# Float32 self-attention of 16 heads: two pairs of PSUM banks for the scores by query, two single banks for the transposed scores, four banks for the projections

## The diff under test

The scores by query get two pairs of banks, 0-1 and 4-5, used in turn, and each tile waits for the maximum of the tile two before it. The transposed scores get banks 2 and 3, one for each half of 512 queries; each half is followed by an exponential of its own (128 x 512), and the half of the next step waits for it. The tiles by query are spread over steps 4 to 12 (two in each of steps 5 to 11), the first of a step between the two halves. The four projections go to banks 7, 0, 1 and 4, the value and output projections to 2, 3, 6 and 7. The sums of exponentials are taken in steps 3 and 6, their inverses in steps 3 to 5 and 13 to 14, and the maxima are transposed in step 13. The number of matmuls is the same.

```diff
--- before
+++ after
@@ -281,14 +281,16 @@
         ROW = [slice(64, 65), slice(0, 1)]
         N_G = 128
         VW = [QS[1][0], QS[1][1], KH[1][0], KH[1][1]]
-        NAT_B = (4, 5, 7, 9, 11, 13)
+        U_B = (7, 0, 1, 4)
+        F_B = (7, 6, 3, 2)
+        V_B = (2, 3, 6, 7)
 
         def maxima_at(t):
 
             first = [0]
-            for x in range(4, 14):
-                first.append(first[-1] + 1 + (x in NAT_B))
-            return range(first[t - 4], first[t - 3]) if 4 <= t < 14 else range(0)
+            for x in range(4, 13):
+                first.append(first[-1] + 1 + (5 <= x < 12))
+            return range(first[t - 4], first[t - 3]) if 4 <= t < 13 else range(0)
 
         def pe_l0(e):
             def turned(b):
@@ -299,7 +301,7 @@
                     if i >= 2:
                         e.wait_ge(s["t_xl"], 4 * b + i - 1)
                     elif b:
-                        e.wait_ge(s["a_exp"], N_G)
+                        e.wait_ge(s["a_max"], N_G)
                     for j in range(2):
                         for k in range(2):
                             t = e.transpose(PS[:, 4 + i % 2, k * 256 + j * 128:k * 256 + (j + 1) * 128],
@@ -315,19 +317,17 @@
                     t = mm3(e, PS[:, bk, :], (a_wh[:, wk], a_wl[:, wk]), (a_xh[:, k, cs], a_xl[:, k, cs]), k == 0, k == 1)
                 t.then_inc(s["a_pj"], 1)
 
-            def natural(n, m, ahead):
-                i, a = m // 2, m % 2
-                bk = 6 if ahead and m % 2 else 0
+            def natural(n, m):
+                i, a, bk = m // 2, m % 2, 4 * (m % 2)
                 if m == 0:
                     e.wait_ge(s["a_low"], 4 * n + 3)
                     e.wait_ge(s["a_cp"], 64 * (n + 1))
                     if n:
                         e.wait_ge(s["a_mhd"], n)
-                        e.wait_ge(s["a_nz"], 2 * ((n - 1) // 8 * 8))
-                if m == 8:
+                if m == 1:
                     e.wait_ge(s["a_low"], 4 * n + 4)
-                if 16 * n + m > ahead:
-                    e.wait_ge(s["a_max"], 16 * n + m - ahead)
+                if m >= 2:
+                    e.wait_ge(s["a_max"], 16 * n + m - 1)
                 for half in range(2):
                     t = mm(e, PS[:, bk + half, :], QS[n % 2][a][:, i * 128:(i + 1) * 128],
                            KH[n % 2][a][:, half * 512:half * 512 + 512], True, True)
@@ -340,7 +340,7 @@
             def weigh(g):
                 n, k = g // 16, g % 8
                 h = 2 * (n % 8) + (g % 16) // 8
-                e.wait_ge(s["a_exp"], g + 1)
+                e.wait_ge(s["a_exp"], 2 * g + 2)
                 if k == 0:
                     e.wait_ge(s["a_z"], 2 * (g // 8))
                 for q in range(2):
@@ -357,13 +357,13 @@
 
             def first_pair(n, b):
                 e.wait_ge(s["a_z"], 32 * b)
-                for u, bk in enumerate((7, 6, 3, 2)):
+                for u, bk in enumerate(F_B):
                     proj(n, u, bk)
 
             def project(b):
                 e.wait_ge(s["a_nz"], 16 * (b + 1))
                 e.wait_ge(s["a_wo"], 16 * (b + 1))
-                e.wait_ge(s["a_exp"], N_G * (b + 1))
+                e.wait_ge(s["a_exp"], 2 * N_G * (b + 1))
                 if b == 0:
                     e.wait_ge(s["a_low"], 36)
                     e.wait_ge(s["t_xl"], 8)
@@ -392,11 +392,11 @@
                     else:
                         e.wait_ge(s["a_low"], 4)
                     for k in range(2):
-                        t = mm3(e, PS[:, 2 + v % 4, 0:256], (a_xh[:, k, js], a_xl[:, k, js]), (w[:, 0, k, :], w[:, 1, k, :]),
+                        t = mm3(e, PS[:, V_B[v % 4], 0:256], (a_xh[:, k, js], a_xl[:, k, js]), (w[:, 0, k, :], w[:, 1, k, :]),
                                 k == 0, k == 1)
                     t.then_inc(s["a_vp"], 1)
                     if v % 3 != 1 and m < 16:
-                        natural(n0, m, 1)
+                        natural(n0, m)
                         m += 1
                     if v == 25:
                         rows_turned(n0)
@@ -404,47 +404,42 @@
                     g, n, t = N_G * b + x, n0 + x // 16, x % 16
                     nxt = n + 1 < n0 + 8
                     a, k = t // 8, t % 8
+                    if x == 0:
+                        e.wait_ge(s["a_ve"], 32 * (b + 1))
+                        e.wait_ge(s["a_zero"], 12)
                     if nxt and t == 0:
                         if n > n0:
                             e.wait_ge(s["a_nz"], 2 * (n - 1))
                         proj(n + 1, 0, 7)
-                    if x == 0:
-                        e.wait_ge(s["a_ve"], 32 * (b + 1))
-                        e.wait_ge(s["a_zero"], 12)
-                    elif x >= 2:
-                        e.wait_ge(s["a_exp"], g - 1)
-                    ks = slice(k * 128, (k + 1) * 128)
-                    for w, x_ in ((KH, QS), (KL, QM)):
-                        if w is KL and t == 0:
+                    ks, ms = slice(k * 128, (k + 1) * 128), list(maxima_at(t)) if nxt else []
+                    for half in range(2):
+                        if x:
+                            e.wait_ge(s["a_exp"], 2 * g - 1 + half)
+                        cs = slice(half * 512, half * 512 + 512)
+                        mm(e, PS[:, 2 + half, :], KH[n % 2][a][:, ks], QS[n % 2][a][:, cs], True, False)
+                        if t == 0:
                             e.wait_ge(s[f"row{n % 2}"], 32 * (n // 2 + 1))
-                        for half in range(2):
-                            ins = mm(e, PS[:, 2 + 2 * (g % 2) + half, :], w[n % 2][a][:, ks],
-                                     x_[n % 2][a][:, half * 512:half * 512 + 512], w is KH, w is KL)
-                    ins.then_inc(s["a_s"], 1)
-                    ms = list(maxima_at(t)) if nxt else []
-                    if ms:
-                        natural(n + 1, ms[0], 0)
-                    if nxt and t == 14:
+                        mm(e, PS[:, 2 + half, :], KL[n % 2][a][:, ks], QM[n % 2][a][:, cs], False, True).then_inc(s["a_s"], 1)
+                        if ms and half == 0:
+                            natural(n + 1, ms[0])
+                    if nxt and t == 13:
                         rows_turned(n + 1)
                     if x % 2 and x >= 3:
                         weigh(g - 3)
                         weigh(g - 2)
                     if nxt and 1 <= t < 4:
-                        if t == 3:
+                        e.wait_ge(s["a_mhd"], n + 1)
+                        proj(n + 1, t, U_B[t])
+                    if x >= 16 and t in (3, 6):
+                        if t == 6:
+                            e.wait_ge(s["a_nz"], 2 * (n - 1) + 1)
+                        elif nxt:
                             e.wait_ge(s["a_low"], 4 * (n + 1) + 1)
                         else:
-                            e.wait_ge(s["a_mhd"], n + 1)
-                        proj(n + 1, t, (7, 0, 1, 7)[t])
-                    if x >= 16 and t in (5, 10):
-                        if t == 10:
-                            e.wait_ge(s["a_nz"], 2 * (n - 1) + 1)
-                        elif nxt:
-                            e.wait_ge(s["a_low"], 4 * (n + 1) + 4)
-                        else:
                             e.wait_ge(s["a_nz"], 2 * (n - 1))
-                        totals(n - 1, t // 10, 7)
+                        totals(n - 1, t // 6, 7)
                     if len(ms) > 1:
-                        natural(n + 1, ms[1], 0)
+                        natural(n + 1, ms[1])
                 weigh(N_G * (b + 1) - 2)
                 weigh(N_G * (b + 1) - 1)
                 if b == 0:
@@ -506,28 +501,29 @@
                 for v in range(32):
                     q, j = v // 8, v % 8
                     e.wait_ge(s["a_vp"], 32 * b + v + 1)
-                    e.activation(a_V[:, j, q * 256:(q + 1) * 256], PS[:, 2 + v % 4, 0:256], ACT.Copy).then_inc(s["a_ve"], 1)
+                    e.activation(a_V[:, j, q * 256:(q + 1) * 256], PS[:, V_B[v % 4], 0:256], ACT.Copy).then_inc(s["a_ve"], 1)
                     if v in (10, 12):
                         query(n0, v // 12)
                     if v == 25:
                         max_rows(n0)
                 for x in range(N_G):
                     g, n, t = N_G * b + x, n0 + x // 16, x % 16
-                    e.wait_ge(s["a_s"], g + 1)
                     if g >= N_P:
                         f = g - N_P
                         e.wait_ge(s["a_pv"], f + 1)
                         e.wait_ge(s["a_add"], 7 * (f // 8) + max(f % 8, 1))
-                    e.activation(a_P[:, g % N_P, :].rearrange("p (h n) -> p h n", h=2),
-                                 PS[:, 2 + 2 * (g % 2):4 + 2 * (g % 2), :], ACT.Exp).then_inc(s["a_exp"], 1)
+                    for half in range(2):
+                        e.wait_ge(s["a_s"], 2 * g + half + 1)
+                        e.activation(a_P[:, g % N_P, half * 512:half * 512 + 512], PS[:, 2 + half, :],
```

(33 more changed lines are left out.)

## The program it belongs to

```python
scale = 1.0 / sqrt(64)                                  # w_q, w_k, w_v: 16 heads, 256 -> 64
q = einsum('bsd,hdk->bhsk', x, w_q)                     # b = 2, s = 1024
k = einsum('bsd,hdk->bhsk', x, w_k)
v = einsum('bsd,hdk->bhsk', x, w_v)
weights = softmax(einsum('bhqk,bhmk->bhqm', q, k) * scale, axis=-1)
z = einsum('bhqm,bhmk->bhqk', weights, v)
z = transpose(z, (0, 2, 1, 3)).reshape(b, s, 16 * 64)
x = layernorm(x + (x + z @ w_o))
```

## Where the time went without the edit

| what | before |
|---|---|
| time, median of 3 runs | 2859.93 us (2859.83 to 2861.23) |
| the profiled execution's own time | 2857.74 us |
| its span in the profile | 2855.9 us |
| TensorE matmul, busy | 2534.5 us (89%) |
| VectorE (DVE), busy | 1726.1 us (60%) |
| ScalarE (ACT), busy | 1252.6 us (44%) |
| GpSimd (POOL), busy | 864.1 us (30%) |
| chain that ended last: TensorE matmuls, row maxima (L569), reciprocals (L577) | 69%, 7%, 3% |

### Its profile

The page is one execution under the profiler, slowest core; times in us unless marked ns, Lnnn a source line. Parts: engine busy times, 40 slices in busy tenths (PEclk is TensorE's granted clock), DMA queues, the critical chain, the costliest instruction groups (busy, mean ns, idle before and its releaser), DMA issues.

```text
span 2855.9 us, 35436 instructions
## 1 busy us (share of the span) xinstructions
PE 2534.5 (89%) x13838; PEld 1735.4 (61%) x13840; DVE 1726.1 (60%) x3089; ACT 1252.6 (44%) x1759; POOL 864.1 (30%) x445
## 2 busy tenths in 40 slices
PE   8889888988898879989999999998999999986662
PEld 6444444844444457979898889896555555554431
DVE  5465554476555454687534443445888777846977
ACT  4444444244444414334444444442566555642342
POOL 4666667166665723000301110201010000004323
PEclk9999999999999979999999999999999999997885
DMA  2000001000000021000101010002232222201000
GB/s 72 12 12 15 19 12 41 5 19 12 12 23 8 1 82 44 1 30 1 45 15 30 30 42 1 8 1 56 67 78 65 64 64 60 60 1 39 1 1 30
DMA packets 49639, 84.22 MB, mean 29 GB/s; under 512 B 9912, under 2 KB 30016, under 8 KB 49472
## 3 DMA queue, kind: packets, MB, share of 16 engines
q1 hardware_dynamic: 49328, 81.88, 11.2%
q10 hardware_dynamic: 144, 0.07, 0.0%
HBM read 37.49 MB, written 2.10 MB: 14 GB/s over the span
## 4 chain that ended last, share of the span: by engine, by line
PE 70%; DVE 21%; issue 3%; ACT 2%; POOL 2%; DMA 0%; SPq 0%; DVEq 0%; ACTq 0%; POOLq 0%
PE PS L85 69%; DVE a_nm L569 7%; DVE PS L577 3%; DVE m_gl L1095 2%; POOL a_sum L674 1%; DVE s_nm L1521 1%; DVE x_E L1920 1%; DVE x_rd L1904 1%; DVE a_QS L555 1%; DVE st_s L232 1%; DVE x_sm L1925 1%; DVE X L271 1%; POOL f_H L2126 1%; PE PS L1977 0%; DVE st_r L258 0%
## 5 line engine op out<-in xcount | busy, mean ns | idle before, releaser
L674 POOL TENSOR_TENSOR a_sum<-a_sum,a_P 128x1024 f32<-128x1024 f32 x192 | 455.1, 2370 | 230.9 <-ACT a_P L521 219.2
L1095 DVE TENSOR_TENSOR m_gl<-m_g,m_gh 128x512 fp32r<-128x512 f32 x288 | 258.0, 901 | 386.6 <-ACT m_g L934 386.6
L521 ACT ACTIVATE a_P<-PS 128x1024 f32<-128x1024 f32 x256 | 260.9, 1025 | 402.4 <-PE PS L85 400.7
L569 DVE TENSOR_REDUCE a_nm<-PS 128x1 f32<-128x1024 f32 x256 | 310.6, 1215 | 194.7 <-PE PS L85 192.9
L931 ACT ACTIVATE m_gh<-PS,cols 128x512 fp32r<-128x512 f32 x288 | 198.5, 689 | 470.0 <-PE PS L85 470.0
L1521 DVE TENSOR_REDUCE s_nm<-PS 128x1 f32<-128x512 f32 x512 | 344.7, 688 | 70.0 <-PE PS L85 67.4
L85 PE MATMUL PS<-m_w2h,m_gh 128*128 128x256 f32 x1152 | 324.6, 282 | 19.0 <-DVE m_gl L1095 18.8
L1438 ACT ACTIVATE s_P<-PS 128x1024 f32<-128x1024 f32 x256 | 262.0, 1024 | 165.7 <-PE PS L85 165.1
L85 PE MATMUL PS<-m_w2l,m_gh 128*128 128x256 f32 x1152 | 323.2, 281 | 0.0
L85 PE MATMUL PS<-m_w2h,m_gl 128*128 128x256 f32 x1152 | 323.0, 280 | 0.0
L85 PE MATMUL PS<-a_KH,a_QS 128*128 128x512 f32 x512 | 187.8, 449 | 89.9 <-DVE a_nm L569 87.3
(11 more groups left out here) (304 smaller groups left out, 4424.9 us busy)
## 6 DMA issues: line engine op xcount, KB each, us to landing
m_raw<-in_m_w SPq DMA_DIRECT2D x16, 1024.0 KB, 5.3
s_Q<-s_T SPq DMA_DIRECT2D x128, 128.0 KB, 2.4
s_K<-s_T SPq DMA_DIRECT2D x128, 128.0 KB, 2.4
a_KH<-a_KH SPq DMA_DIRECT2D x64, 128.0 KB, 2.3
a_wr<-in_w_qk SPq DMA_DIRECT2D x16, 256.0 KB, 2.9
X<-in_x SPq DMA_DIRECT2D x4, 512.0 KB, 6.1
a_P<-in_w_v SPq DMA_DIRECT2D x8, 256.0 KB, 5.8
a_P<-in_w_o SPq DMA_DIRECT2D x2, 1024.0 KB, 5.5
```

The lines of the kernel that those rows point to most:

```text
L521: e.activation(a_P[:, g % N_P, :].rearrange("p (h n) -> p h n", h=2), PS[:, 2 + 2 * (g % 2):4 + 2 * (g % 2), :], ACT.Exp).then_inc(s["a_ex ...
L569: e.tensor_reduce(a_nm[:, n % 2, 8 * a + i:8 * a + i + 1], PS[:, bk:bk + 2, :], AX.XY, ALU.max, negate=True).then_inc(s["a_max"], 1)
L674: e.tensor_tensor(o[:, :], a_P[:, (g - 1) % N_P, :] if k == 1 else o[:, :], a_P[:, g % N_P, :], ALU.add).then_inc(s["a_add"], 1)
L1095: e.tensor_tensor(m_gl[r][:, :], m_g0[r][:, :], m_gh[r][:, :].bitcast(F32), ALU.subtract).then_inc(s["m_gl"], 1)
```

## Timing with the edit

The edit saved 2.5% of the run time.

| what | before | after |
|---|---|---|
| time, median | 2859.88 us (4 runs, 2853.24 to 2861.23) | 2784.19 us (4 runs, 2783.54 to 2790.27) |
| ratio to before, 95% interval | | 0.9745 (0.9724 to 0.9765) |
| span of the profiled execution (its own time) | 2855.9 us (2857.74 us) | 2781.9 us (2783.76 us) |
| five or four pairs in a row, per pair | 57.0 us (four: 104.23 to 332.29) | 51.6 us (five: 115.59 to 373.52) |
| chain that ended last: matmuls, maxima, reciprocals | 69%, 7%, 3% | 75%, 1%, 1% |

A forecast was written before the change was run, and what follows sets the result against it. TensorE's matmuls plus waits for maxima through one shared pair of banks were taken to bound 14 overlapped pairs: 57.2 us each becomes 46.9 + 2.3 = 49.2 us, so 2859.9 - 112 = 2748 us, range 2712 to 2795 us.

The forecast's parts named there:

- the round trip through the exponential: Transposed scores on single banks: each half waits for the step before's exponential; other matmuls between most steps' halves speak against stalls.
- The way to the other side: Transposed scores: losing their second banks stops TensorE 0.6 us in each of 256 steps, costing 154 us: 2902 us; slower, chance 0.06.
- 46.9 us of matmuls: TensorE in each of 14 overlapped pairs: 195 matmul records at 0.240 us each, out of 57.2 us.
- 2.3 us of waits: Left per overlapped pair: second tile waiting for the last projection's low part, and steps without tiles short beside an exponential.

## Review

### Why the prediction was right, and where its sum was off

The forecast was 2748 us, 112 us less than before; 2784.19 us were measured, 76 us less.

**What bounds the pair.** The change acts on 14 pairs of heads, each worked while the next is prepared. The prediction said that in them TensorE waited for the maxima of the scores by query, because these tiles shared one pair of banks, and that a second pair would let the maxima run beside the matmuls. That is the main cause of the measured outcome: with a second pair of banks for the tiles by query, TensorE's matmuls waited 87.3 us for the maxima before and 1.4 us after, its loads of weights 180.1 and 59.8 us. With one pair of banks put back and everything else of the change kept, the kernel took 2952 us, against 2784 us with two: 168 us. That is more than the whole gain, because the rest of the change with one pair is a loss of 95 us against the kernel before. How that loss divides among the single banks, the new places of the tiles and of the sums is open: with one pair, moving the first tile of each step behind both halves gave 2932 us, and the intervals of the two runs overlap.

**The other part of the change, the transposed scores on single banks.** The prediction held that other matmuls would hide the round trip through the exponential. With halves it is mostly so: the matmuls of the transposed scores sat idle for exponentials for 16.1 us in the whole block, and cutting each half's exponential from 596 to 384 ns took the median only from 2784 to 2778 us, within the noise. But the halves are what makes it so. With one exponential over both banks the kernel took 2858 us, the time of before (ratio 1.0011), since every second step waited 1.2 us: the chain through a pair passes over six exponentials of 1.03 us instead of three of 0.61 us. The gain is thus the second pair of banks for the tiles by query, paid for with banks that the transposed scores can only spare because their exponentials come by halves. The way to the other side that the prediction named was real, and lay 74 us away in this run rather than 154 us.

**The exponentials' cost.** They were taken at up to 0.689 us per half and took 0.596 us; ScalarE's busy time in a pair rose from 25.6 to 27.7 us, which did not bound the pair, as said. Two times fix a fixed part and a slope: (1025 - 596) / 512 = 0.84 ns per column and 167 ns for each operation. The Trainium skill, "ScalarE: Activation LUTs", section "What ACT_TABLE_LOAD costs", gives 186 ns + 0.833 ns per column for an activation with immediate scale and bias. An estimate by it is 612 ns for a half; the trace has 596 ns.

**Where the sum was off: 46.9 us of matmuls and 2.3 us of waits in a pair.** That made 49.2 us. Measured were 51.6 us, and 14 x 2.4 us = 34 us are nearly all of the 36 us missing. Counted by the matmul records that start in each stretch of the pair (193 in all) at 0.240 us each, 5.3 us are over, nearly all in three parts. The first, nearly half, is at the opening of the tiles. There VectorE has to take two reciprocals of 1.7 us each, the last low part (1.4 us), two maxima and a quotient. From 801.20 to 810.05 us of the trace after the change it was busy for 8.74 of 8.85 us, while TensorE started only 27 records, 6.5 us of work at 0.240 us each: 2.4 us too long. The prediction compared VectorE's 32.7 us with TensorE's 46.9 us over the whole pair and so missed that in these steps VectorE is the fuller one. Runs bear it out: with the first half's reciprocals cut to 16 columns a pair took 50.1 us and the kernel 2767.6 us; with the first half's sums and reciprocals moved one step earlier, so that the first reciprocal follows a wait of VectorE, a pair took 50.4 us and the kernel 2772.1 us. These are 1.5 and 1.2 us less a pair, two ways to take off the same wait and not to be added.

The second part is the rate. The prediction read 0.240 us a record from the longest run of matmuls without a stall, 68 records in 16.34 us, in which no tile by query stands. In the kernel after, the run of 76 records through the tiles took 19.40 us, 0.255 us each, at the same granted clock of 1.00 and with no wait on the chain. That is 1.2 us more, which the prediction's rate puts at nothing; what makes these records slower wasn't tried. The third, 1.6 us from 829.47 to 840.15, is the stretch behind the last tile, where the chain passes over three exponentials of a half; with short exponentials a pair took 50.9 us, 0.7 us less.

**The last pair of each batch.** The prediction left it as it was. It became about 3 us slower. Its time from the transposition of the maxima (L338) to the end of GpSimd's last addition, first before, then after, in the chain of waits:

```profile
958.02 0.28 PE PS L338
...
967.37 2.38 POOL a_sum L674
...
997.41 2.35 POOL a_sum L674
```

```profile
882.48 0.11 PE PS L338
...
916.00 2.39 POOL a_sum L670
...
928.57 2.35 POOL a_sum L670
```

Before, GpSimd's additions carry the chain from 967.37 us on, 9.4 us behind the transposition; the whole takes 41.7 us. After, they do so only from 916.00 us on, 33.5 us behind it, and the whole takes 48.4 us. Some 3.4 us of the difference are one step, because the transposition moved from step 14 to step 13 (832.76 less 829.30 in the trace's pair), so about 3.3 us are lost. There are no tiles to stand between the halves there, and the chain passes over exponentials. Twice 3.3 us beside 14 x 5.4 us = 76 us saved in the overlapped pairs gives 69 us, of 74 us by the two spans. The other 5 us lie behind that last addition (1856.1 us to the end before, 1851.0 us after), and no run says why.

**A share that the prediction did not name: the clock.** In the kernel before, the granted clock of most of the 14 pairs was 0.97 (in one of them it stood at 0.50 for 2.6 us behind a wait of 2.58 us at the opening of the tiles); in three it was 1.00, though one of these had the same wait. One of those three, then the pair behind it, from one transposition of the maxima to the next:

```profile
core 0: us, PE busy (x) PEld busy (x) DVE busy (x) ACT busy (x) POOL busy (x), PEclk, DMA share, GB/s
161.31:217.61 56.30, 49.18 (x193) 25.43 (x193) 32.70 (x31) 25.57 (x32) 35.04 (x16) 1.00 0.06 14
217.61:274.75 57.14, 50.42 (x194) 26.42 (x194) 32.71 (x31) 25.59 (x32) 35.04 (x16) 0.97 0.06 15
```

The pairs at 1.00 took 56.3 us and those at 0.97 57.1 to 57.4 us (the first pair of each batch aside), so the clock cost 0.8 to 1.1 us of such a pair; the last before 958 us, at 0.94, took 59.3 us. An estimate from these times is some 12 us of the 76 us. A pair at 1.00 still lost 4.7 us more than one after the change (51.6 us), so the waits are the larger part by far. After the change the granted clock in the pairs is 1.00. It was read in the traces and not isolated by a run.

### What to carry to other kernels

Count PSUM banks by the wait that each saves. The bank that a slow reader holds (a maximum of 1.2 us after 0.5 us of matmuls) is worth a second copy, and a reader that can work by halves can give one up, if other matmuls stand between the halves; neither move alone did it here (2952 us with halves and one pair of banks for the tiles, 2858 us with two pairs and whole exponentials, against 2853 to 2860 us before). Then compare the engines' work in the steps where the waits are, not over the whole pair: VectorE carried the chain for 9 us of a pair, and was busy for nearly all of them, though it was busy for only 32 of 52 us in the pair; moving two reciprocals by one step won 10 to 12 us more. And take the rate of matmuls from a stretch with the same mix of work: 0.240 us a record in one stretch was 0.255 us in another.

### What the runs showed of the hardware that was not expected

- A reciprocal of 128x256 takes 1.75 us on VectorE, longer than a maximum over 128x1024 (1.22 us): some 6.8 ns a column against 1.2 ns. The Trainium skill, "VectorE: DVE Perf Modes", section "First, the fixed hardware budget", describes the reciprocal as an iterative division with a repeat count of 8. The long time in the trace fits that, though no run here tests it.
- In the kernel before, TensorE's granted clock stood at 0.50 (1.2 GHz) for 2.6 us behind a wait of 2.58 us in the opening of the tiles, and at 0.99 ahead of it. Behind the same wait in another pair, 2.58 us that ended at 181.89 us, it stayed at 1.00 (2.4 GHz). So one and the same wait can be followed by either level. In the pairs after the change it was 1.00.
